# An unread product of weights at each of the 64 positions of the first period

## The diff under test

At every position of the first period, ahead of the position's dense steps, PE multiplies a 128x128 block of the prepared weights `Wqk` with 512 columns of the same tensor, into the first half of `EX`. No engine reads this product, it signals no semaphore and waits for none. `EX` is next written by the scores of batch 0 in the period that follows. All other periods are as they were.

```diff
+            def keep_clock():
+
+                nc.tensor.matmul(EX[:, 0, :], Wqk[:, 0, 0, 0:P], Wqk[:, 0, 0, :], start=True, stop=True)
+
...
             def period(p, lo, hi, has_dense, lead, par):
                 for pos in range(POSITIONS):
...
+                    if hi == 0 and lo == 1:
+                        keep_clock()
                     for b, _, step, i in steps(chain, p, par, pos, has_dense, lead):
                         dense(b, step, i)
```

## The computation

```python
xn = layernorm(x)
x = x + attn0(xn, W_qkv) + ffn0(xn, w_gate, w_up, w_down)   # one head of 256; FP4-quantised inputs, weights and h, silu(g) * u
xn = layernorm(x)
x = x + attn1(xn, Wq, Wk, Wv) + tree(xn, ...)   # 16 heads of 16 with rotary q, k; 255 sigmoid gates -> 256 leaf weights -> out
```

## The kernel as it stood

| what | value |
|---|---|
| time, median of 3 | 2148.84 us (2148.1 to 2154.83) |
| profiled execution | 2149.73 us |
| its span | 2147.9 us |
| PE busy | 1923.3 us (90%), 11030 matmuls |
| DVE (VectorE) busy | 1418.1 us (66%) |
| ACT (ScalarE) busy | 1067.3 us (50%) |
| POOL (GpSimd) busy | 939.5 us (44%) |
| mean granted PE clock | 0.945 |
| PE's share of the chain that ended last | 71% |

### One profiled run, no edit

The page is one execution under the profiler, slowest core; times in us unless marked ns, Lnnn a source line. Parts: engine busy times, 40 slices in busy tenths (PEclk is TensorE's granted clock), DMA queues, the critical chain, the costliest instruction groups (busy, mean ns, idle before and its releaser), DMA issues.

```text
span 2147.9 us, 35380 instructions
## 1 busy us (share of the span) xinstructions
PE 1923.3 (90%) x11030; PEld 1255.7 (58%) x11030; DVE 1418.1 (66%) x2458; ACT 1067.3 (50%) x1661; POOL 939.5 (44%) x1022
## 2 busy tenths in 40 slices
PE   4968899999989899998989999898999989899776
PEld 3857565655756565665756556565656657565321
DVE  9547666766766666776667677666667767666641
ACT  3332554545455554645555464555546454554534
POOL 3554435354444535454444545444454543435100
PEclk7979899999999999999999999999999999999965
DMA  3001001001010100101010110101011010101010
GB/s 111 1 15 42 25 31 50 31 31 39 29 38 31 48 32 32 38 29 42 29 47 31 34 39 26 41 31 44 32 35 38 25 45 30 41 31 40 29 42 11
DMA packets 59821, 76.05 MB, mean 35 GB/s; under 512 B 13553, under 2 KB 34032, under 8 KB 59632
## 3 DMA queue, kind: packets, MB, share of 16 engines
q1 hardware_dynamic: 58864, 72.60, 9.8%
q10 hardware_dynamic: 768, 1.05, 0.2%
HBM read 13.83 MB, written 8.39 MB: 10 GB/s over the span
## 4 chain that ended last, share of the span: by engine, by line
PE 71%; DVE 10%; issue 4%; ACT 2%; SPq 1%; POOL 1%; DMA 0%; DVEq 0%; ACTq 0%; POOLq 0%
PE dense L308 11%; PE max L702 9%; PE dense L309 9%; PE dense L310 9%; PE pv L726 7%; DVE negm L1172 6%; PE exp L713 5%; PE dense L628 5%; PE dense L653 4%; PE dense L658 4%; PE dense L690 2%; PE dense L646 2%; PE dense L585 2%; SPq L441 1%; PE pv L742 1%
## 5 line engine op out<-in xcount | busy, mean ns | idle before, releaser
L1172 DVE TENSOR_REDUCE negm<-max 128x2 f32<-128x1024 f32 x512 | 625.5, 1222 | 375.4 <-PE max L702 373.1
L904 ACT ACTIVATE pe_buf<-exp 128x1024 f32<-128x1024 f32 x512 | 524.5, 1024 | 510.5 <-PE exp L713 501.8
L702 PE MATMUL max<-KS,QS 48*128 48x512 f32 x1024 | 257.9, 500 | 68.2 <-DVE negm L1172 47.3
L726 PE MATMUL pv<-pe_buf,V 128*17 128x512 f32 x2048 | 286.3, 632 | 1.9 <-ACT pe_buf L904 1.1
L702 PEld LDWEIGHTS max<-KS,QS 48*128 48x128 f32 x1024 | 98.7, 189 | 279.6 <-DVE negm L1172 144.9
L713 PE MATMUL exp<-QS,KS 50*128 50x512 f32 x1024 | 230.1, 444 | 16.6 <-ACT pe_buf L904 13.9
L1220 POOL TENSOR_TENSOR hv<-hv,rcp 128x704 f32<-128x704 f32 x64 | 88.8, 1387 | 291.5 <-DVE rcp L962 291.5
L1313 POOL TENSOR_TENSOR y<-y,fo 128x256 f32<-128x256 f32 x64 | 46.8, 731 | 334.1 <-DVE fo L1181 334.1
L308 PE MATMUL dense<-Wgu,qT 128*128 128x352 f32 x512 | 181.9, 355 | 1.1 <-DVE x L1025 1.1
L1224 POOL TENSOR_TENSOR hv<-hv,hc 128x704 f32<-128x704 f32 (+1 forms) x80 | 131.7, 1647 | 84.2 <-DVE hc L971 84.1
L309 PE MATMUL dense<-Wgu,qT 128*128 128x352 f32 x512 | 165.0, 322 | 0.0
(11 more groups left out here) (204 smaller groups left out, 3954.6 us busy)
## 6 DMA issues: line engine op xcount, KB each, us to landing
QS<-parts SPq DMA_DIRECT2D x768, 32.0 KB
KS<-parts SPq DMA_DIRECT2D x768, 32.0 KB
x<-in_L_attn_x SPq DMA_DIRECT2D x16, 512.0 KB, 4.1
out<-y SPq DMA_DIRECT2D x16, 512.0 KB, 3.0
QS<-nmT ACTq DMA_DIRECT2D x128, 8.0 KB
y<-in_L_attn_W_qkv SPq DMA_DIRECT2D x1, 768.0 KB, 8.0
pq<-in_L_ffn_w_down SPq DMA_DIRECT2D x1, 704.0 KB, 9.2
parts<-in_L_ffn_w_gate SPq DMA_DIRECT2D x1, 640.0 KB, 5.3
```

What stands on the lines that cost most here:

```text
L702: last = nc.tensor.matmul(MX[:, a, :], QS[r:r + KDATA, j, t * P:(t + 1) * P], KS[r:r + KDATA, j, :], start=True, stop=True)
L726: last = nc.tensor.matmul(PV[q:q + D + 1, :], V1[:, par, m, h, :], pe_buf[:, v % NE, :], start=(m == 0), stop=(m == T - 1))
L904: nc.scalar.activation(pe_buf[:, s:s + 2, :], EX[:, :, :], ACT.Exp, scale=D ** -0.5).then_inc(exp_done, 1)
L1172: nc.vector.tensor_reduce(negm[:, g % 2, t, a:a + 2], MX[:, :, :], AX.X, ALU.max, negate=True)\
```

## A guess before measuring

TensorE was taken to bound the kernel where the change acts. From 2148.84 us, plus 10.5 us for the products, minus 2.5 us won through the clock, it predicted 2156.8 us, range 2149.5 to 2161.

## Measured

The edit cost 1.1% of the run time.

The change makes the kernel slower: median 2176.71 us in five executions (2165.42 to 2185.47), against 2151.47 us before. The ratio is 1.0113, 95% interval 1.0074 to 1.0152, about 24 us.

The account below looks back on a forecast made before the run.

Parts of the forecast that it names:

- TensorE bounds the first period: First period, about 50 to 152 us: TensorE runs almost without a gap up to 101.9 us.
- each product costs 0.23 us: Gapless stretch of the first period: each extra 512-column pass takes 0.23 us at full clock, 0.42 us at half.
- The delay up to the transpose of the last hidden tile hT: Positions 3 to 33, before hT turns at 111.75 us: 2 passes at 0.42 and 29 at 0.23 make 7.5 us.
- most falls of the clock stay: Long waits of the first period: products only nibble at them (4.23 becomes about 3.1 us, 4.97 about 4.3).
- some 2.5 us are won back: Half-clock passes where a fall is avoided: QK would give 2.3 us, out 2.9; 2.5 us taken as won.
- the net cost of the products: Whole kernel: about 10.5 us added by products in the first period, less 2.5 us won through the clock.
- nothing later has slack: After the first period: the delay of about 10.5 us stays, since TensorE remains the bound.
- adds 64 passes and removes nothing: First period: 64 extra passes on TensorE, free where they fall into waits, otherwise about 10.5 us together.
- The strongest way out: Clock stays up at the start and through waits at 111, 121, 142 us: 10 us back, about 2149 us, not slower.

Follow-up runs that it names:

- the second run: The changed kernel with 64 calls of tiny matmuls more, put ahead of the preparation where TensorE idles: 2175.21 us, ratio 1.0114 against the kernel before.

## Afterwards

### Why the prediction was wrong

The main cause of the slowdown is where the loop's code came to lie, not the work that was added. The 64 products are 128 instructions ahead of the loop over periods. The queue that I take for TensorE's made loads of 16 KB (104 of them, 1.70 MB, before). A load holds 256 instructions, as far as the runs tell: with 256 more there was one load more (105) and with 512 two (106), and the loop ran as before, while with 128 more (105) or 384 (106) each return of the loop to its head had a second wait. Moved by half a load, TensorE stops a few instructions after each return, for 1.8 to 2.3 us at the five returns of the change (10.1 us in all), and each time a load of q8 lands 1.3 to 1.4 us before it goes on. With the half load alone the waits are 1.6 to 2.4 us (9.7 us in all), and a load lands 1.1 to 1.4 us before their end. That the head of the loop now reaches the end of a load there, and TensorE waits for the next one, is my reading of these loads and of the runs with the code moved; the profile names no releaser. With 128 instructions of tiny matmuls put where TensorE idled, and no product, the kernel took 2168.2 us, ratio 1.0081 (about 17 us), with the same second wait. With the products kept and the code moved on to a whole load, it took 2153.9 us, ratio 1.0029 (about 6 us), without it. By these ratios the two add up to some 24 us, and the change measured 24 us (1.0113). By the medians it is 17.6 and 3.3 us against 25.2, so the sum holds only to within the spread of the executions.

Of the 21.0 us that the five returns cost in the profile of the change, 8.9 us are longer issue waits (19.9 us in all for 11.0). The other 12 us I put down to the half clock that follows (0.50 from 528.4 to 536 us at the first return): TensorE was busy for 12.9 us more with the same 6842 matmuls (1174.7 for 1161.8 us), and in the 15 us behind the first return the granted clock was 0.66 for 0.89. That the waits bring the clock down is not shown by a run of its own; each kernel with the second waits had both.

In all seven kernels TensorE has a wait of about 2 us with no releaser at each of the five returns (9.8 to 11.5 us for the five, at `max`, the first product behind the return), and the loads counted fit 256 instructions each: 16 KB in 256 is 64 bytes an instruction, as had been assumed for the second run.

Point by point:

- That TensorE bounds the first period and each product costs 0.23 us there was right: in the profile after, a product moves its successor by 0.23 us.
- The delay up to the transpose of the last hidden tile hT was put at 7.5 us and measured 6.0 us (117.75 us for 111.75).
- That most falls of the clock stay was right: QK, the first product behind the second norm, still ran at half clock (0.50 from 132 to 136 us). That some 2.5 us are won back was not. `out`, the last product of batch 0 in this period, did take 3.69 us for 6.43. But behind it TensorE waited 1.84 us for ScalarE's `xn` of the next batch, which came 7.5 us late (begun at 157.25 us for 149.79), and its transposes began at 159.47 us for 152.47. Soon after, from 163 to 167 us, the granted clock was 0.50, in a stretch that had run at 1.00. At GpSimd's second `y<-x,bias`, with all products done, the delay was 11.0 us (241.97 for 231.01 us).
- So the net cost of the products, put at 8.0 us, was 11 us at the loop's start in the profile of the change. With the code's place put right the loop began 8.9 us late in the profile, and the time was 2 to 10 us longer (1.0010 to 1.0048). That 8.0 us lies among these figures is in part luck, since the 2.5 us in it were not won.
- The step that failed is that the delay is carried through the later periods unchanged, "nothing later has slack", and that the change "adds 64 passes and removes nothing". It counted the new instructions as time on TensorE only, and not as code that moves a loop behind them, which alone cost 17 us with no product in the kernel. The rows for it stood in the profile before: five waits of 2.0 to 2.5 us marked "issue" (no engine released them), one for each return, with two loads of q8 beside the first (from 511 to 517 us) and as many beside each of the others. I read them as the loop's head being loaded anew each time. That where it lies has a price, only the runs showed.
- The strongest way out was sought on the wrong side: it asked whether the clock could give back 10 us, not whether something could cost twice as much.

### What to carry to other kernels

Instructions added ahead of a loop, even where their engine is idle, can slow the loop by moving its code: here 128 instructions, free where they stood, cost 17 us over five returns. When a small change to code costs or wins more than its work, look in the waits for "issue" at the loop's return, and repeat the measurement with the code moved by some more instructions; only then is the change itself measured. When idle work is added to move code, count what the trace executes, not the calls.

### What the runs showed of the hardware that had not been expected

- With the code ahead of the loop longer by 128 or 384 instructions, a return of the loop had two waits with no releaser: 1.89 and 2.27 us at the first return of the change, three matmul groups apart, against one wait of 2.45 us before.
- A shift by whole loads cost nothing that the time shows: 256 and 512 instructions more gave ratios of 1.000 and 1.0002.
- A float32 matmul of 32x32 was executed as two matmuls and two weight loads (128 of each for 64 calls), while the 128x512 product of the change, on the weights' float32r type, was executed as one (64 of 64).
- The second waits, of about 2 us in a full stretch, cost more than themselves: with half a load's shift alone the waits grew by 9.2 us (20.2 for 11.0) and the five returns by 17.7 us. TensorE's busy time grew by 8.7 us (1170.5 for 1161.8), its mean granted clock there being 0.96 for 0.98.
